# Own term, a bias and a constant taken off TensorE, and nodes dealt to partitions by fours, in a four-layer graph network

### Which function is being tuned?

```
x: (16, 512, 128)   adj: (16, 512, 512), float32
# 0: relations: A = [adj, adj, shift, adj^T, adj^T, shift^T, eye]
HW  = x @ W[:, :128] + (W_edges * W[:, 128:]).sum(...)      # 7 relations, a constant row in each
x   = layernorm(x + max over r of (A_r @ HW_r) + b)         # b: (512, 128)
# 1: GCN: h = bn1(x); g = bn2(lrelu(adj @ h @ w1 + b1))
x   = layernorm(x + lrelu(adj @ g @ w2 + b2) + adj @ h @ w_skip + b_skip)
# 2: GIN: h = (1 + eps) * x + adj @ x
x   = layernorm(x + relu(h @ W1 + b1) @ W2 + b2)
# 3: conv over the nodes (1 and 17 taps) beside message passing, into a GRU
s   = x @ w_se.T + b_se;  A = exp(-|s_n - s_m|^2)
x_conv = relu(bn(conv17(relu(bn(conv1(x))))) + x)
x_nmp  = A @ relu(x @ w_msg.T + b_msg)
x   = layernorm(x + GRU([x_conv, x_nmp], x))
```

### Which lines change?

- Nodes are dealt by fours: partition p of tile t holds node 4p + t. Loads and stores of x, the adjacency and the output thus move neighbouring rows in one piece. Matmuls whose moving operand is the adjacency or the kernel of distances read its columns four elements apart. Where the order of nodes matters (the convolution), ScalarE and VectorE read and write by phase.
- The own term of the GIN stage is added by GpSimd onto the diagonal elements of the adjacency's hi and lo parts, once the GCN stage has read them for the last time.
- The second bias of the GIN stage is added to x2 by GpSimd. The constant of the last relation is taken from the others and put into the bias of the layer.
- The distance matmuls have 128 rows of contraction instead of 36; the rest are zeros.
- The lists of all engines are in new orders, the loads and the warm-up matmuls among them.

```diff
 def adjacency_load(dst, src, g, some, loaded):
-    sp.dma_start(dst[:, t], src[g, rows].rearrange("(t p) m -> p t m", p=P)).then_inc(loaded, 16)
+    sp.dma_start(dst[:, t], src[g].rearrange("(p t) m -> p t m", t=T)[:, t]).then_inc(loaded, 16)
 def x_load(g):
-    sp.dma_start(graph[g].x_in, x[g].rearrange("(t p) c -> p t c", p=P)).then_inc(x_loaded[g], 16)
+    sp.dma_start(graph[g].x_in, x[g].rearrange("(p t) c -> p t c", t=T)).then_inc(x_loaded[g], 16)
...
 run([    # SyncE
-    (edges_load, 0), (edges_load, 1), (at_load, 0, 0), (x_load, 0), (consts_load,), (at_load, 0, 1),
-    (at_load, 0, 2), (at_load, 0, 3), (a_load, 0), (at_load, 1, 0), (w_gcn_load,), (x_load, 1),
-    (w_rel_load,), (bias_rows_load,), (w_back_load, 0), (a_load, 1), (rel_b_load,), (at_load, 1, 1),
...
+    (at_load, 0, 0), (edges_load, 1), (edges_load, 0), (x_load, 0), (at_load, 0, 1),
+    (at_load, 0, 2), (consts_load,), (at_load, 0, 3), (w_gcn_load,), (at_load, 1, 1),
+    (at_load, 1, 0), (w_rel_load,), (rel_b_load,), (x_load, 1), (a_load, 0), (bias_rows_load,),
+    (a_load, 1), (w_back_load, 2), (w_back_load, 0), (w_back_load, 1), (store, 0, 0), (store, 0, 1),
...
+def own_terms(g):      # GpSimd
...
+    step(p.tensor_scalar(b.own, b.at_diag, SW, 1.0, ALU.mult, ALU.mult))
+    stepped()
+    own_at[g] = step(p.tensor_tensor(b.own, b.own, diagonal[:].unsqueeze(1).to_broadcast([P, T, P]), ALU.add))
+def own_terms_hi(g):
...
+    pool.wait_ge(s["p2_psum"], g + 1)
+    pool.wait_ge(pool_step, own_at[g])
+    own_at[g] = step(p.tensor_copy(b.hi_diag, b.own))
+def own_terms_lo(g):
...
+    lo_part(b.lo_diag, b.own, b.hi_diag).then_inc(s["diag_done"], 1)
...
+def x2_and_bias(g):
...
+    p.tensor_tensor(b.x2, b.x2, gin_b2.unsqueeze(1).to_broadcast([P, T, C]), ALU.add)\
+        .then_inc(s["x_bias_done"], 1)
...
+def in_tiles(part, t):
+    return dealt(part[:, t])      # "p (q t) -> p t q", t=4
...
 def relations(g, t):
-    rest(second[:, 0:3 * C], sum_rows, rank_rel[:, 4 * C:])
+    rest(second[:, 0:2 * C], sum_rows, rank_rel[:, 4 * C:])
...
 def gin_aggregate(g):
-    pe.wait_ge(s["diag_done"], 1)
+    pe.wait_ge(s["diag_done"], g + 1)
     for t in range(T):
         pe.wait_ge(s["x2_hi_done"], T * g + t + 1)
-        hi_times(b.bank[2], b.x2_pair[0][:, t], (b.at_hi[:, t], b.at_lo[:, t]), t == 0)
-    for t in range(T):
-        hi_times(tile(b.bank[2], t), b.x2_pair[0][:, t], (diagonal_pair[0][:], diagonal_pair[1][:]))
+        hi_times(tiles(b.bank[2]), b.x2_pair[0][:, t], (in_tiles(b.at_hi, t), in_tiles(b.at_lo, t)), t == 0)
 def gin_aggregate_lo(g):
     pe.wait_ge(s["x2_lo_done"], g + 1)
     for t in range(T):
-        rest(tile(b.bank[2], t), b.x2_pair[1][:, t], diagonal_pair[0][:], False)
-    for t in range(T):
-        last = rest(b.bank[2], b.x2_pair[1][:, t], b.at_hi[:, t], t == T - 1)
+        last = rest(tiles(b.bank[2]), b.x2_pair[1][:, t], in_tiles(b.at_hi, t), t == T - 1)
 def gin_out(g):
-    bias_product(tiles(b.bank[3]), "gin2", T)
...
 def distances(g, t):
-    nc.tensor.matmul(b.bank[2 + t % 2], b.left_rows[:, t * P:(t + 1) * P], b.right_rows[:], start=True,
+    nc.tensor.matmul(b.bank[2 + t % 2], b.left_rows[:, t * P:(t + 1) * P], b.right_rows, start=True,
...
 run([    # TensorE
-    (warm_up, 4), (warm_up, 4), (warm_up, 2), (edge_terms,), (adjacency_x, 0, 0), (warm_up, 2),
-    (transpose_x, 0), (warm_up, 2), (adjacency_x, 0, 1), (transpose_a, 0), (adjacency_x, 0, 2),
...
+    (warm_up, 4), (warm_up, 4), (warm_up, 2), (warm_up, 2), (adjacency_x, 0, 0), (edge_terms,),
+    (adjacency_x, 0, 1), (warm_up, 2), (transpose_x, 0), (transpose_a, 0), (adjacency_x, 0, 2),
```

More of the change, by code:

```diff
@@ L81 @@
 NB = BCOLS["gin2"][1]
+NROW = BCOLS["se"][1]
 NBIAS = NB + N
@@ L184, in graph_buffers @@
             b.at_in, b.at_hi, b.at_lo = at_in[:, 0:T], at_hi[:, 0:T], at_lo[:, 0:T]
+            b.at_diag, b.hi_diag, b.lo_diag = (
+                part[:].rearrange("p a b -> p (a b)")[:, 0:T * (N + 1)].rearrange("p (t m) -> p t m", t=T)[:, :, 0:N]
+                .rearrange("p t (q k) -> p t q k", k=T)[:, :, :, 0]
+                for part in (at_in, at_hi, at_lo))
             b.a_hi, b.a_lo = pair("a", [P, T, N])
@@ L196, in graph_buffers @@
             b.x1_skip, b.y4 = tiled[4], row[4]
-            b.conv_sum = row[4].rearrange("p (e u) -> p e u", e=2)
+            b.conv_sum = row[4]
             two = own("two", [P, 2, N])
             b.hid, b.gates, b.msg = two, two, two[:, 0].rearrange("p (t c) -> p t c", t=T)
+            b.own = two[:, 1].rearrange("p (t c) -> p t c", t=T)
             b.h1 = own("h1", [P, 3, HALF])
@@ L223, in graph_buffers @@
             b.feat_cols = own("feat_cols", [P, T, P], BF16)
-            b.left_rows, b.right_rows = own("left_rows", [KD, N], BF16), own("right_rows", [KD, N], BF16)
+            b.dist_rows = own("dist_rows", [P, 2, N], BF16)
+            b.left_rows, b.right_rows = b.dist_rows[:, 0], b.dist_rows[:, 1]
             b.stats = [own(f"stats{k}", [P, T, 6]) for k in range(4)]
@@ L329, in W, with dealt, by_phase, phase_of @@
             return w_hi[:, a + lo:b], w_lo[:, a + lo:b]
+        def dealt(nodes):
+            return nodes.rearrange("p (q t) -> p t q", t=T)
+        def by_phase(whole):
+            return whole.rearrange("p (b e q) -> p e b q", b=2, e=2)
+        def phase_of(u):
+            return u.rearrange("p (q b) -> p b q", b=2)
         def half_of(half):
@@ L343, in adjacency_load @@
             def adjacency_load(dst, src, g, some, loaded):
-                t, rows = slice(some[0], some[-1] + 1), slice(some[0] * P, (some[-1] + 1) * P)
-                sp.dma_start(dst[:, t], src[g, rows].rearrange("(t p) m -> p t m", p=P)).then_inc(loaded, 16)
+                t = slice(some[0], some[-1] + 1)
+                sp.dma_start(dst[:, t], src[g].rearrange("(p t) m -> p t m", t=T)[:, t]).then_inc(loaded, 16)
             def at_load(g, part):
@@ L375, in bias_rows_load @@
                 rows = slice(ONE_AT, ONE_AT + 2)
-                sp.dma_start(bias_sb[rows, 0:NB], biases[rows, 0:NB]).then_inc(s["bias_rows_loaded"], 16)
+                sp.dma_start(bias_sb[rows, 0:NROW], biases[rows, 0:NROW]).then_inc(s["bias_rows_loaded"], 16)
             def rel_b_load():
-                sp.dma_start(bias_sb[:, NB:], biases[:, NB:]).then_inc(s["rel_b_loaded"], 16)
+                sp.dma_start(gin_b2, biases[:, NROW:NB]).then_inc(s["rel_b_loaded"], 16)
+                for k in range(T):
+                    rows, cols = slice(k * P // T, (k + 1) * P // T), slice(NB + k * C, NB + (k + 1) * C)
+                    sp.dma_start(rel_b[rows], biases[:, cols].rearrange("(p t) c -> p t c", t=T))\
+                        .then_inc(s["rel_b_loaded"], 16)
             def store(g, half):
@@ L459, in vectors, with distance_zeros @@
                 step(p.tensor_scalar(own_gain[:], vec[:, VEC_EPS:VEC_EPS + 1], SW, SW, ALU.mult, ALU.add))
+            def distance_zeros(g):
+                nc.gpsimd.memset(graph[g].dist_rows[:], 0.0).then_inc(s["memsets_done"], 1)
             def idents():
@@ L469, in gin_diagonal @@
                 step(p.tensor_scalar(diagonal[:], ident_f, own_gain[:], None, ALU.mult))
-                stepped()
-                step(p.tensor_copy(diagonal_pair[0][:], diagonal[:]))
-                stepped()
-                lo_part(diagonal_pair[1][:], diagonal[:], diagonal_pair[0][:]).then_inc(s["diag_done"], 1)
+            def own_terms(g):
+                b = graph[g]
+                for loaded in at_loaded[g]:
+                    pool.wait_ge(loaded, 16)
+                pool.wait_ge(s["edge_psum"], 2)
+                step(p.tensor_scalar(b.own, b.at_diag, SW, 1.0, ALU.mult, ALU.mult))
+                stepped()
+                own_at[g] = step(p.tensor_tensor(b.own, b.own, diagonal[:].unsqueeze(1).to_broadcast([P, T, P]), ALU.add))
+            def own_terms_hi(g):
+                b = graph[g]
+                pool.wait_ge(s["p2_psum"], g + 1)
+                pool.wait_ge(pool_step, own_at[g])
+                own_at[g] = step(p.tensor_copy(b.hi_diag, b.own))
+            def own_terms_lo(g):
+                b = graph[g]
+                pool.wait_ge(pool_step, own_at[g])
+                lo_part(b.lo_diag, b.own, b.hi_diag).then_inc(s["diag_done"], 1)
             def gcn_fold():
@@ L648, in relation_rows, with relation_last @@
                                         (slice(2 * C, 4 * C), first[:, 2 * C:], MASK_COL),
-                                        (slice(4 * C, NREL * C), second[:, 0:3 * C], MASK_ONE)):
+                                        (slice(4 * C, NRANK), second[:, 0:2 * C], MASK_ONE)):
                     ins = nc.scalar.activation(rows_f[:, cols], src, ACT.Copy, scale=mask_sb[:, mask:mask + 1])
                 ins.then_inc(s["rel_rows_done"], 1)
+            def relation_last():
+                last, rows = graph[1].bank[3][:, 2 * C:3 * C], slice(ONE_AT, ONE_AT + 2)
+                act.wait_ge(s["edge_psum"], 2)
```

(80 more changed lines are left out.)

258 lines of the change are left out of this document (135 added, 123 removed).

### Where does the old version spend its time?

One profiled execution on the slowest core, in us unless ns is written; L12 is line 12 of the kernel. 1 busy time (PEld: TensorE's weight loads), 2 busy tenths in 40 slices (PEclk: granted clock), 3 DMA queues, 4 the chain that ended last, 5 costly groups with the idle time before them and its releaser, 6 DMA issues.

```text
span 125.5 us, 2315 instructions; the slowest of 8 cores (123.9 to 125.5 us)
## 1 busy us (share of the span) xinstructions
PE 110.0 (88%) x770; PEld 67.7 (54%) x770; DVE 96.5 (77%) x272; ACT 77.8 (62%) x175; POOL 53.9 (43%) x103
## 2 busy tenths in 40 slices
PE   6929999999999999999867789999999999999510
PEld 2305864565655545635543349885678555468300
DVE  1345799999999978797999984949644498579992
ACT  4038497972408458569586589078999564365452
POOL 8009880840141040552940007894799985000000
PEclk9985599999999999999999999999999999999975
DMA  0989999950000000000000000000000000000014
GB/s 19 178 222 315 285 296 322 347 190 11 0 3 8 0 0 0 0 0 0 5 0 0 0 0 8 0 0 0 0 5 0 0 0 5 0 0 0 0 48 122
DMA packets 4991, 7.50 MB, mean 60 GB/s; under 512 B 482, under 2 KB 2786, under 8 KB 4852
## 3 DMA queue, kind: packets, MB, share of 16 engines
q1 hardware_dynamic: 4980, 7.36, 19.7%
HBM read 6.83 MB, written 0.52 MB: 59 GB/s over the span
## 4 chain that ended last, share of the span: by engine, by line
PE 63%; DVE 17%; ACT 5%; DMA 5%; POOL 3%; issue 2%; SPq 1%; ACTq 0%; DVEq 0%
PE psum L1351 20%; PE psum L1341 7%; PE psum L1342 6%; PE psum L1346 5%; PE psum L1347 5%; DMA row<-in_x_dram 5%; PE psum L1429 3%; DVE stats L1002 2%; PE psum L1388 2%; PE psum L1372 2%; PE psum L1335 2%; DVE row L1066 2%; PE psum L1337 2%; PE psum L1336 2%; PE psum L1757 1%
## 5 line engine op out<-in xcount | busy, mean ns | idle before, releaser
L1346 PE MATMUL psum<-h_hi,w_hi 128*128 128x256 f16 (+1 forms) x52 | 11.8, 273 | 0.0
L1347 PE MATMUL psum<-h_hi,w_lo 128*128 128x256 f16 (+1 forms) x52 | 11.7, 272 | 0.0
L417 POOL TENSOR_TENSOR w_lo<-w_raw,w_hi 128x512 f16<-128x512 f32 (+2 forms) x5 | 6.2, 1247 | 12.8 <-ACT w_hi L601 7.3
L695 ACT ACTIVATE pair_hi<-row,shift,rstd 128x128 f16<-128x128 f32 x16 | 6.6, 482 | 6.4 <-POOL shift L499 5.1
L1341 PE MATMUL psum<-at_hi,pair_hi 128*128 128x512 f16 x24 | 9.1, 380 | 1.2 <-ACT pair_hi L695 0.7
L417 POOL TENSOR_TENSOR a_lo<-a_in,a_hi 128x512 f16<-128x512 f32 x8 | 9.5, 1219 | 0.5 <-ACT a_hi L601 0.5
L1351 PE MATMUL psum<-at_hi,pair_lo 128*128 128x512 f16 x32 | 9.2, 379 | 0.0
L1342 PE MATMUL psum<-at_lo,pair_hi 128*128 128x512 f16 x24 | 9.1, 379 | 0.0
L1066 DVE TENSOR_REDUCE row<-psum 128x128 f32<-128x896 f32 x8 | 8.6, 1081 | 0.4 <-PE psum L1351 0.2
L1187 DVE SCALAR_TENSOR_TENSOR a_in<-psum,at_in 128x512 f32<-128x512 f32 x8 | 5.4, 684 | 3.4 <-ACT psum L795 3.3
L1372 PE MATMUL psum<-zeros 128*128 128x512 f16 x16 | 6.9, 585 | 1.2 <-DVE zeros L902 1.2
(11 more groups left out here) (259 smaller groups left out, 361.1 us busy)
## 6 DMA issues: line engine op xcount, KB each, us to landing
w_raw<-in_weights_dram SPq DMA_DIRECT2D x1, 1088.0 KB, 15.5
at_in<-in_adjT_dram SPq DMA_DIRECT2D x4, 256.0 KB, 6.5
a_in<-in_adj_dram SPq DMA_DIRECT2D x2, 512.0 KB, 9.7
at_in<-in_adjT_dram SPq DMA_DIRECT2D x2, 512.0 KB, 10.9
w_raw<-in_weights_dram SPq DMA_DIRECT2D x1, 642.0 KB, 12.2
row<-in_x_dram SPq DMA_DIRECT2D x2, 256.0 KB, 8.6
out_dram<-row SPq DMA_DIRECT2D x4, 128.0 KB, 2.0
w_raw<-in_weights_dram SPq DMA_DIRECT2D x1, 448.0 KB, 11.6
```

What stands on the lines that cost most here:

```text
L417: return nc.gpsimd.tensor_tensor(dst, src, hi, ALU.subtract)
L695: nc.scalar.activation(dst[:, t], src[:, t], ACT.Identity, scale=b.rstd[k][:, t:t + 1], bias=b.shift[k][:, t:t + 1]).then_inc(s[done], 1)
L1346: nc.tensor.matmul(dst, weights[0], hi, start=start, stop=False)
L1347: nc.tensor.matmul(dst, weights[1], hi, start=False, stop=False)
```

### What were the times without the change?

| | |
|---|---|
| time, median of 3 | 127.74 us (127.13 to 128.56) |
| profiled execution, span of its slowest core | 125.5 us (the cores: 123.9 to 125.5) |
| TensorE busy | 110.0 us, 88% |
| VectorE busy | 96.5 us, 77% |
| ScalarE busy | 77.8 us, 62% |
| GpSimd busy | 53.9 us, 43% |
| chain that ended last | TensorE 63%, VectorE 17%, ScalarE 5%, DMA 5%, GpSimd 3% |

### Faster or slower?

Change in run time: +23.2%.

The changed kernel takes 157.09 us (156.09 to 157.54), the one before 127.44 us beside it: a ratio of 1.2315, 95% interval 1.2242 to 1.2388. The prediction was 124.5 us with a range of 121.8 to 127.0 us. Some executions fall into a slower state, in which the cores of a die show a lower granted clock; the times are medians of all executions, and the ratios leave these out.

The account below looks back on a forecast made before the run. The prediction took TensorE to bound the kernel for most of its length, after a wait for x. It summed 127.7 - 2.2 (work off TensorE) - 1.0 (start) = 124.5 us, range 121.8 to 127.0 us.

Parts of the forecast that it names:

- the way to the other side: Strided matmuls, some 130 or 28 us: a tenth gives back 2.8 us; with GpSimd 1.5 us late for one GIN stage, 128.8 us.
- the chance of 0.09 for slower: Whole kernel: chance of slower by over 1% 0.09, within 1% 0.13, faster by over 1% 0.78.
- Work moved to GpSimd was expected to be hidden: GIN own term and bias on GpSimd: some 8 us for both graphs, hidden as GpSimd is busy only 6.34 us of 20.
- 2.2 us saved on TensorE: For both graphs, GIN diagonal products 1.34 us, GIN bias 0.45 us, last relation's constant 0.45 us; all on the path.
- 1.0 us at the start: x lands 1 us earlier in 2 KB pieces, shorter gap saves perhaps 0.5 us; VectorE may hold back part, so 1.0 us.
- New orders counted as nothing: The new orders were given no effect on the time in the sum.

Follow-up runs that it names:

- the run with four patterns of reading: The changed kernel with later-stage products reading two apart, eight apart, in pairs and in blocks, first adjacency products still four apart, column order wrong there: 159.88 us.

### Why was the prediction wrong?

**The main cause: the moving operand is read four elements apart.** Dealing nodes to partitions by fours makes 132 matmuls of 512 float16 columns read the adjacency, or the kernel of distances, with a stride of 8 bytes. One such matmul follows the last in 0.45 us instead of 0.22 us. The strided reads put alone into the kernel before took it from 126.89 us to 156.44 us, a ratio of 1.2331 against 1.2315 for the whole change, the same within the intervals. 132 x 0.235 us = 31 us is enough for it; a matmul in the stretch at half the clock hardly loses, as at a granted clock of 0.50 a contiguous one needs 0.43 us anyway.

**The step that failed.** The prediction left the stride out of its sum, as free, and named it only as the way to the other side, priced at a tenth of 28 us of such matmuls. It costs 109% of the contiguous time, 29.6 us measured with the strided reads alone. None of the rows that it worked from has a strided moving operand, so the price of the tenth had no measurement behind it, while the exposed amount, 28 us, was almost nine times the whole forecast gain of 3.2 us. The range and the chance of 0.09 for slower took too little account of that.

The Trainium skill, "SBUF — State Buffer", section "Door 1: The DMA port swizzle", says that memory is read in lines of 16 bytes, that two hits in a line are enough for full bandwidth, and that strides up to 4 float32 or 8 bfloat16 elements are free. The lines of 16 bytes agree with the runs: 0.22 us at two elements apart, 0.45 us at four, 0.90 us at eight, and 0.45 us for neighbouring pairs 16 bytes apart. The free stride does not: at four apart there are two hits in a line and a matmul takes twice as long, at eight four times. The measurement decides; for a moving operand of float16 at the full clock, four hits in a line (two elements apart) were within 5% of the full rate, and two hits doubled the time.

**Work moved to GpSimd was expected to be hidden; it is not free even when GpSimd has time.** Eight operations for the own term, added to the kernel before and written to a spare buffer, cost 6.5 us (134.17 against 127.63 us). The prediction counted whether GpSimd was busy, and in its way to the other side whether it was late. What it costs is VectorE's time: four scalings of 128 x 128 float32 take 1.1 us alone and, in that run, 3.1 and 2.9 us beside GpSimd's operations, and they stand between one layer and the next. The work itself was mis-sized too: ten operations were put at 8 us, by a mean of 0.8 us that mixes short and long ones, and eight of them kept GpSimd busy 9.5 us longer (63.4 against 53.9 us). The Trainium skill, "SBUF — State Buffer", section "Terms", says that VectorE and GpSimd share a pair of ports, which one of them holds for a whole instruction while the other is blocked. The trace agrees: in the changed kernel with contiguous reads, the first of four such scalings started 0.08 us after a GpSimd operation of 1.26 us and took 1.26 us itself. And with GpSimd made to wait, in the changed kernel with contiguous reads and the own term on TensorE, the four went from 4.72 us to 1.11 us and the kernel from 137.92 to 135.56 us.

**The costs do not add up, because the larger one hides the other.** With the reads made contiguous the changed kernel still took 139.16 us, a ratio of 1.0970: some 12 us above the kernel before. In the changed kernel TensorE is 74% of the chain that ended last and busy 13.71 us of the 14 from 46 to 60 us; VectorE's scalings there took 2.25 and 2.06 us, and the delay falls into the longer matmuls. With contiguous reads the scalings took up to 4.78 us, and VectorE is 46% of the chain. Of the 12 us, the own term back on TensorE gave 1.2 us, which is within the intervals of the two ratios, and going back to the old orders after that 5.7 us (137.92 to 132.21 us). The split depends on what is undone first: in the old orders, the own term's work on GpSimd cost 6.5 us by itself. The remaining 4.7 us lie in the dealt layout, the two biases and the 128-row distances, and were not separated; their trace has GpSimd's bias addition pushing other work beside VectorE's norm, and a lower granted clock for TensorE in five of eight cores.

**2.2 us saved on TensorE.** The prediction took the diagonal products, a bias and a constant off TensorE and counted all of their time as saved. The price of a matmul was right: diagonal products of 128 columns went at 0.056 us each. But no run shows the saving in the time. The whole change is no faster than the strided reads alone (1.2315 and 1.2331). With the 1.3 us of diagonal products put back and their work taken off GpSimd, the kernel with contiguous reads got no slower (139.16 to 137.92 us); TensorE waited between 46 and 60 us there, but how much of the 1.3 us those waits took up was not separated from what GpSimd's lighter list gave back.

**1.0 us at the start.** x did land earlier, at 7.21 us instead of 8.94 us, more than the 1 us predicted. It bought nothing that the traces show: with contiguous reads the relations of both graphs and the first eight matmuls of the GCN layer were through at 43.4 us, against 42.2 us in the kernel before. The constants stand later in the list of loads there, they landed at 11.69 us, and TensorE waited 3.47 us for the identity made from them, with the clock at 0.60 from 10 to 15 us. The prediction looked at the load that moved forward and not at the one that gave way.

**New orders counted as nothing.** They cost 5.7 us with contiguous reads and the own term on TensorE; 2.4 us of the time came back when GpSimd was only made to wait, with one of its operations moved ahead. ScalarE hands over its last scaled weights at 41.60 us instead of 59.15, so GpSimd's long operations run just when VectorE scales. How the rest of the 5.7 us divides among the five engines' lists and the loads was not tested.

### What carries over to other kernels?

Before changing a layout, write down how far apart in bytes the moving operand of every matmul will be read, and measure one matmul at that stride: a stride nobody has timed belongs into the sum as a bounded term times its count, not into the tail. In these runs a stride of 4 bytes cost float16 matmuls under 5% and one of 8 bytes doubled their time, so a layout that saves packets at the load can cost far more at each of its uses. And an operation moved to GpSimd should be placed where VectorE is not on the path, or made to wait: idle time of GpSimd is not enough.

### What did the runs show of the hardware that was not expected?

- A matmul of 512 float16 columns followed the last in 0.22 us with its moving elements 2 bytes apart (side by side), 0.22 to 0.23 us at 4 bytes, 0.45 us at 8 bytes, 0.90 us at 16 bytes and 0.45 us with pairs of neighbours 16 bytes apart; blocks of 128 neighbours in another order cost nothing.
- The slow read eight elements apart did not depend on TensorE's clock. In the run with four patterns of reading, matmuls eight elements apart followed each other in 0.88 to 0.90 us at a granted clock of 1.00 (55 to 57 us) and in 0.90 us at 0.52 and 0.50 (57 to 62.5 us). The clock fell in both stretches of such matmuls, from 1.00 to 0.52 at 57 us and from 1.00 to 0.70 at 76 us, with TensorE busy all of the time from 57 and from 76 us; before the first it had been busy 2.93 us of the 5 from 50 to 55 us. Those read two apart, from 66 to 70 us at a clock of 0.50, took 0.43 us instead of 0.22.
- Four VectorE scalings of 128 x 128 float32 took 1.1 us alone and up to 4.78 us beside GpSimd, while its operations of 128 x 512 that read PSUM (0.68 us) kept their time. One of 128 x 4 that reads SBUF and writes PSUM took up to 1.14 us instead of 0.17.
